# Causal attention on one Trainium2 core: the weighted sums of a step move from ahead of both halves of its scores to between them

## The chip, the cores and the metric

The kernel runs on one core of a Trainium2 (trn2) chip. The metric is the device time of one execution in microseconds (us). Five engines work from queues of their own: TensorE (PE; its weight loads are shown as PEld), VectorE (DVE), ScalarE (ACT), GpSimd (POOL) and SyncE (SP, which issues the DMAs). They are held together by semaphores that the kernel waits on explicitly.

## The reference, cut to what matters

The program is a decoder of two layers over x of shape (4, 256, 128): a state space block, a cross attention and a recurrent cell in layer 0; a causal attention, an autocorrelation attention and a mixture of experts in layer 1. The change touches the causal attention of layer 1 (16 heads of 8, rotary positions, batch 4, sequence 256):

```python
score = Q @ jnp.swapaxes(K, -1, -2) / jnp.sqrt(jnp.float16(dim))
score = score - 10000000000.0 * (1.0 - mask)      # mask: lower triangle
weights = jax.nn.softmax(score.astype(jnp.float32), axis=-1)
attn = weights @ V.astype(jnp.float32)
out = merged @ ow.astype(jnp.float32)
```

## The kernel before

The causal attention is tiled by 16 steps: batch b (4) by a group i of four heads (4), n = 4b + i. For each of them the scores are computed twice. The **row** form has queries on the partitions; VectorE takes its maximum (L1527), and every second step it turns the maxima into an offset `mneg` (L1537, L1538). The **column** form has keys on the partitions and the offset already inside the queries; ScalarE takes its exponential into `pT1` (L1151). The row form runs LAG = 3 steps ahead of the column form: the kind ("scores", u, half) issues rows of step u and columns of step u - 3, for two of the four heads per half. One half is 16 small matmuls with mask tiles (L795), then L800, L803, L806 and L810. The kind "stack" (every second step) rebuilds the queries with the offset: four matmuls (L817, L818), a wait on `mneg_ready`, four more (L823); ScalarE copies the result (L968, 128x512).

The kind **"pv"** is what moves. For step m it multiplies the values by the exponentials of all four heads (L834, L835; 16 matmuls), and ScalarE copies the sums to `oc1` (L968, 128x256). They are turned by two transposes at L769 (`turn_sums`, L766), which for step m are issued at the head of the first half of scores six steps later in u, that is one loop step after the weighted sums; VectorE then divides them by the denominators (`shares`, L1509 and L1511). Every fourth step, the kind "turn" (L844) transposes a finished batch, ScalarE copies it, and "out" (L850) projects it; VectorE adds it to x and takes its statistics (L1241, L1224 to L1227).

PSUM has eight banks: four rotate among what ScalarE reads (`act_bank`), four among what VectorE reads (`vec_bank`). Each use takes the next bank of its ring and first waits until the use four places back has been read, counted in the order in which the reader works:

```python
def act_bank(key):
    n = for_act.add(key)
    if n >= 4:
        pe.wait_ge(act_free, n - 3)
    return pbank(for_act, key)
```

A half of scores takes two banks of either ring, "stack", "pv" and "turn" take one of ScalarE's, "out" one of VectorE's. Where the two column banks of a half are neighbours in the ring, ScalarE handles both in one instruction (128x768), otherwise in two (128x384, `two_banks`).

The order of all this is one list, AORDER (L373 to L399), followed by EORDER. TensorE (L772), ScalarE (L1140), VectorE (L1516) and GpSimd (L1695) all walk through the joined list LORDER and issue their part of each kind, so the place of an entry sets its place in every queue. For steps 4 to 11 of the loop variable n, the list reads: pv of n - 2, (turn if n % 4 == 3), scores of n + 3 first half, (stack if n is odd), scores second half, (out if n % 4 == 3). In steps 12 to 15 the row form has ended or ends, and the kinds of the next attention are put between: rows5 and turn5 in 12, queries and spectra in 13, delays in 14, mix and out5 in 15. "back" (L839) takes the part of the turned sums when no row scores are left to carry them. VectorE has no entry under "pv"; nor have GpSimd and SyncE.

Of the kernel before, what the change touches and what calls it, by code (L numbers as in the profile page):

```python
# [24 lines left out]
B = 4  # L25
# [67 lines left out]
def decoder(nc, io):  # L93
    ctx = ExitStack()
    with ctx:
# [278 lines left out]
        AORDER = [("scores", 0, 0), ("scores", 0, 1), ("rows4", 1, 0), ("scores", 1, 0), ("turn4", 1, 0), ("scores", 1, 1), ("corr_vo", 0, 0)]  # L374
        AORDER += [("scores", 2, 0), ("stack", 0, 0), ("corr_vo", 1, 0), ("scores", 2, 1), ("qk", 1, 0)]
        for n in range(4 * B + 4):
            u, b, i = n + LAG, n // 4, n % 4
            if 0 <= n - 2 < 4 * B:
                AORDER.append(("pv", (n - 2) // 4, (n - 2) % 4))
            if 4 * B - 2 * LAG <= n - 3 < 4 * B:  # L380
                AORDER.append(("back", (n - 3) // 4, (n - 3) % 4))
            if n >= 4 and i == 3:
                AORDER.append(("turn", b - 1, 0))
            if u < 4 * B + LAG:
                AORDER.append(("scores", u, 0))
            if n < 4:
                AORDER.append((("lead", 1, 0), ("lead", 1, 1), ("st", 1, 0), ("st", 1, 1))[n])
            if 12 <= n < 16:
                AORDER.append((("rows5", "queries", "delays", "mix")[n - 12], 0, 0))
            if u % 2 == 0 and 4 <= u <= 4 * B:  # L390
                AORDER.append(("stack", (u - 2) // 4, (u - 2) % 4 // 2))
            if u < 4 * B + LAG:
                AORDER.append(("scores", u, 1))
            if n < 3:
                AORDER.append((("qk", 1, 1), ("av", 2, 0), ("av", 3, 0))[n])
            if n >= 4 and i == 3:
                AORDER.append(("out", b - 1, 0))
            if 12 <= n < 19:
                AORDER.append((("turn5", "spectra", "weights", "out5", "rows6", "turn6", "logits")[n - 12], 0, 0))  # L399
# [1331 lines left out]
def program(nc, arrays):  # L1731

    io = {}
    for name, a in arrays.items():
        io[name] = nc.dram_tensor("in_" + name, a.shape, mybir.dt.from_np(a.dtype), kind="ExternalInput").ap()
    for name in ("x", "ctx"):
        io[name] = io[name].rearrange("b (h p) d -> p (b h) d", p=P)
    out = nc.dram_tensor("out_rows", (B, S, D), F32, kind="ExternalOutput").ap()
    io["out"] = out.rearrange("b (h p) d -> p (b h) d", p=P)
    decoder(nc, io)  # L1740
# [98 lines left out]
```

## Time and profile before

| | before |
|---|---|
| median of 3 runs | 418.99 us (417.43 to 419.33) |
| the profiled execution's own time | 417.72 us |
| its span in the profile | 415.9 us |
| busy share of the span: PE, PEld, DVE, ACT, POOL | 86%, 54%, 61%, 53%, 21% |
| mean granted TensorE clock | 0.955 of full |

The profile comes from one execution. Its span leaves out 1.8 us of that execution's own time. Times in the rows are microseconds from the start of the span. An idle time in brackets is that of the engine just before the instruction, with what released it. A wait is put down to the engine whose work ended last, so a line of the same engine can be named for another. A busy share is a mean over stages with different limits, so the stretch of the causal attention (about 262 to 336 us) has to be read by itself.

### The profile page before, as it was taken

Reading aid. Unit: us, or ns where it says so; the run is one execution under the profiler, and the core shown is the slowest. Engines: PE = TensorE matmul, PEld = TensorE weight load, DVE = VectorE, ACT = ScalarE, POOL = GpSimd, SP = SyncE. Lnnn points to the kernel's source line nnn. Section 1 sums busy time; section 2 is a strip of 40 time slices with the busy share of each in tenths; the row PEclk is TensorE's granted clock in tenths of the full one; section 3 lists DMA queues with packets and bytes.
Section 4 is the critical chain, followed back from the end, with each engine's and each line's share of the span. In section 5 each row is a group of like instructions: output and inputs, shape, how many; then the busy total and the mean of one; then the engine's idle time right before and its main releaser. Section 6 shows DMA issues by size and latency. Waiting matters only on the chain.

```text
span 415.9 us, 8334 instructions
## 1 busy us (share of the span) xinstructions
PE 359.4 (86%) x3250; PEld 225.1 (54%) x3250; DVE 252.6 (61%) x659; ACT 222.4 (53%) x418; POOL 85.6 (21%) x127
## 2 busy tenths in 40 slices
PE   2849769889899999899989898898878888699997
PEld 1446356546566555655756545444546545356637
DVE  4957793875776554633534566847784654858361
ACT  2386456996746776676525543586664333414120
POOL 3300553034531713170102110200200020010000
PEclk9968978999999999999999998999999879879999
DMA  8400000000004000000004000000000000000000
GB/s 266 173 0 2 0 1 2 0 2 3 0 2 153 7 2 0 2 2 2 2 2 171 0 2 2 0 3 3 2 3 3 2 0 0 2 1 0 27 0 25
DMA packets 4949, 8.99 MB, mean 22 GB/s; under 512 B 432, under 2 KB 3632, under 8 KB 4656
## 3 DMA queue, kind: packets, MB, share of 16 engines
q1 hardware_dynamic: 4912, 8.48, 6.0%
q8 instruction: 26, 0.43, 0.5%
q14 instruction: 11, 0.09, 0.1%
HBM read 7.95 MB, written 0.52 MB: 20 GB/s over the span
## 4 chain that ended last, share of the span: by engine, by line
PE 63%; DVE 15%; ACT 15%; issue 4%; POOL 1%; DMA 1%; DVEq 0%; ACTq 0%; POOLq 0%
PE ps L520 6%; PE ps L650 5%; PE ps L937 4%; PE ps L917 4%; PE ps L662 4%; PE ps L919 4%; PE ps L495 3%; PE ps L510 3%; ACT regA L1151 3%; PE ps L673 2%; PE ps L730 2%; ACT regB L1095 2%; PE ps L483 2%; ACT regA L1095 2%; PE ps L795 2%
## 5 line engine op out<-in xcount | busy, mean ns | idle before, releaser
L1095 ACT ACTIVATE regA<-ps,shift,rnk 128x256 f32<-128x256 f32 x80 | 38.2, 573 | 8.8 <-PE ps L650 8.8
L1667 POOL TENSOR_TENSOR rnk<-ssq,half 128x8 f32<-128x8 f32 x24 | 40.4, 1685 | 2.0
L1527 DVE TENSOR_REDUCE regA<-ps 128x6 f32<-128x768 f32 (+1 forms) x36 | 30.7, 865 | 15.6 <-PE ps L806 15.5
L1151 ACT ACTIVATE regA<-ps 128x768 f32<-128x768 f32 (+1 forms) x41 | 25.9, 669 | 16.7 <-PE ps L810 16.5
L1652 POOL TENSOR_SCALAR rtmp<-mv 128x2 f32<-128x2 f32 x24 | 6.1, 256 | 126.2 <-DVE mv L1227 125.9
L1195 ACT ACTIVATE regA<-ps 128x512 f32<-128x512 f32 x18 | 10.7, 597 | 36.7 <-PE ps L917 36.6
L968 ACT ACTIVATE regA<-ps 128x256 f32<-128x256 f32 (+2 forms) x44 | 20.7, 506 | 13.4 <-PE ps L835 9.9
L1095 ACT ACTIVATE regB<-ps,shift,rnk 128x256 f32<-128x256 f32 x48 | 23.3, 577 | 2.9 <-PE ps L650 2.8
L1627 DVE TENSOR_TENSOR regA<-regA,ps 128x512 f32<-128x512 f32 x18 | 12.3, 686 | 17.7 <-PE ps L919 16.2
L473 PE MATMUL ps<-w_k,urow 128*128 128x128 f32 x40 | 9.4, 347 | 14.2 <-DVE urow L1233 14.0
L917 PE MATMUL ps<-uT,regB 128*128 128x512 f32 x36 | 21.3, 677 | 0.0
L919 PE MATMUL ps<-uT,regB 128*128 128x512 f32 x36 | 20.2, 644 | 0.0
L1414 DVE RECIPROCAL regA<-ps 128x256 f32<-128x256 f32 x8 | 14.1, 1757 | 9.4 <-PE ps L662 9.4
L1278 DVE TENSOR_TENSOR regA<-ps,regA 128x256 f32<-128x256 f32 x16 | 6.8, 422 | 20.3 <-PE ps L520 16.2
L650 PE MATMUL ps<-regA 64*128 64x256 f32 x128 | 17.2, 386 | 1.9 <-ACT regB L994 1.3
L650 PE MATMUL ps<-regA,regB 64*128 64x256 f32 x128 | 18.1, 402 | 0.0
L1653 POOL TENSOR_TENSOR rstd<-rtmp,half 128x2 f32<-128x2 f32 x24 | 17.4, 726 | 2.0
L968 ACT ACTIVATE regB<-ps 128x512 f32<-128x512 f32 (+1 forms) x25 | 11.7, 495 | 10.8 <-PE ps L546 4.8
L1241 DVE TENSOR_TENSOR x<-x,ps 128x256 f32<-128x256 f32 x16 | 6.6, 412 | 17.9 <-PE ps L937 9.5
L937 PEld LDWEIGHTS ps<-regB,regA 128*128 128x128 f32 x144 | 16.5, 192 | 1.5 <-issue 1.0
L520 PE MATMUL ps<-regA,regB 128*32 128x256 f32 x160 | 16.8, 382 | 0.0
L937 PE MATMUL ps<-regB,regA 128*128 128x128 f32 x144 | 16.7, 276 | 0.0
(292 smaller groups left out, 889.4 us busy)
## 6 DMA issues: line engine op xcount, KB each, us to landing
regB<-in_e SPq DMA_DIRECT2D x1, 1736.0 KB, 7.0
w_x<-in_xw SPq DMA_DIRECT2D x1, 1219.0 KB, 10.0
w_l<-in_l SPq DMA_DIRECT2D x1, 773.0 KB, 11.0
regA<-in_h SPq DMA_DIRECT2D x1, 544.0 KB, 6.2
w_m<-in_m SPq DMA_DIRECT2D x1, 530.0 KB, 6.3
w_f<-in_f SPq DMA_DIRECT2D x1, 514.5 KB, 9.9
x<-in_x SPq DMA_DIRECT2D x2, 256.0 KB, 3.6
cx<-in_ctx SPq DMA_DIRECT2D x1, 512.0 KB, 7.5
```

Of the source, the lines that this page charges most:

```text
L520: last = pe.matmul(t[32 * g:32 * g + 32, :], of[:, at:at + 32], pT[4 * c + g][:, kt, :], start=(kt == 0), stop=(kt == 3))
L650: last = pe.matmul(banks[r][:, kt % 2 * 256:(kt % 2 + 1) * 256], keys[rows, :], qT[rows, c, at:at + S], start=True, stop=True)
L662: last = pe.matmul(t[32 * g:32 * g + 32, :], weigh, pT[4 * c + g][:, kt, :], start=(kt == 0), stop=(kt == 3))
L917: pe.matmul(t, w1, uT[0][:, 2 * p:2 * p + 2, :], start=True, stop=True).then_inc(act_full, 1)
L919: pe.matmul(t, w3, uT[0][:, 2 * p:2 * p + 2, :], start=True, stop=True).then_inc(vec_full, 1)
L937: last = pe.matmul(t[:, hf * P:(hf + 1) * P], hid[:, k, at:at + P], G["w_out"][:, k * P:(k + 1) * P], start=(k == 8), stop=(k == 7))
L968: act.activation(dst, src, ACT.Copy, scale=scale).then_inc(act_free, 1)
L1095: last = act.activation(pT[n % XH][:, 2 * v + kt, :], scores[:, kt, :], ACT.Exp, bias=shift[:, 1:2], scale=rnk[:, v, 2 * b + kt, n % XH:n ...
L1151: act.activation(pT1[:, (b - LAG) % 3, g:g + of.stop - of.start, :], scores[:, :, 0:3 * P], ACT.Exp, scale=1.0 / 11.3125)\
L1527: last = vec.tensor_reduce(mx[:, b % 2, i, heads, :], scores[:, :, 0:3 * P].rearrange("p g (m k) -> p g m k", m=3), AX.X, ALU.max)
L1653: pool.tensor_tensor(dst, tmp, half[:, 0:n], ALU.pow).then_inc(done, 1)
L1667: pool.tensor_tensor(rnk[:, s, tile, :], ssq[:, s, tile, :], half[:, 0:XH], ALU.pow).then_inc(rnk_ready, 1)
```

## The change

One entry of AORDER moves. For loop steps 2 to 15, "pv" of step n - 2 stands no longer ahead of both halves of the scores of the step, but directly ahead of the second half, behind "lead", "st", "rows5", "queries", "delays", "mix" and "stack" where the step has them. For loop steps 16 and 17, which have no scores, it stays where it was. No instruction is added or taken away.

```diff
@@ -375,7 +375,7 @@
         for n in range(4 * B + 4):
             u, b, i = n + LAG, n // 4, n % 4
-            if 0 <= n - 2 < 4 * B:
+            if n >= 4 * B and n - 2 < 4 * B:
                 AORDER.append(("pv", (n - 2) // 4, (n - 2) % 4))
@@ -389,6 +389,8 @@
             if u % 2 == 0 and 4 <= u <= 4 * B:
                 AORDER.append(("stack", (u - 2) // 4, (u - 2) % 4 // 2))
+            if 2 <= n < 4 * B:
+                AORDER.append(("pv", (n - 2) // 4, (n - 2) % 4))
             if u < 4 * B + LAG:
                 AORDER.append(("scores", u, 1))
```

## Rows read from the trace of the kernel before

**Rows 1.** Head of the profile's page.
```profile
span 415.9 us, 8334 instructions
```

**Rows 2.** Busy time by stretch: us, then PE, PEld, DVE, ACT, POOL, PEclk, DMA share, GB/s.
```profile
279.00:307.00 28.00, 23.61 (x594) 13.94 (x583) 20.80 (x49) 19.37 (x39) 2.94 (x5) 1.00 0.01 2
...
327.30:330.60 3.30, 3.30 (x24) 2.55 (x24) 0.62 (x3) 1.48 (x3) 0.00 (x0) 0.51 0.03 5
```

**Rows 3.** Timeline of PE, steps 4 and 7: start, us, what, idle before and releaser.
```profile
280.74 0.41 PE L769 MATMUL ps<-w_k,regA 128*128 128x128 f32 x2 [0.41 <-DVE regA L1527]
...
289.30 0.66 PE L834 MATMUL ps<-regA,regB 128*32 128x256 f32 x8 [0.61 <-ACT regA L1151]
```

**Rows 4.** Timeline of PE, from inside step 8 to the start of step 11.
```profile
295.33 0.33 PE L795 MATMUL ps<-regA 32*32 32x256 bf16 x16
...
296.55 0.66 PE L834 MATMUL ps<-regA,regB 128*32 128x256 f32 x8 [0.61 <-ACT regA L1151]
...
297.36 0.44 PE L769 MATMUL ps<-w_k,regA 128*128 128x128 f32 x2
297.73 0.33 PE L795 MATMUL ps<-regA 32*32 32x256 bf16 x16
...
298.27 0.28 PE L817 MATMUL ps<-regA 128*128 128x256 f16 x1
...
298.71 0.39 PE L823 MATMUL ps<-regA 128*128 128x128 f16 x4
299.10 0.33 PE L795 MATMUL ps<-regA 32*32 32x256 bf16 x16
...
301.05 0.41 PE L769 MATMUL ps<-w_k,regA 128*128 128x128 f32 x2 [0.53 <-ACT regA L968]
...
303.13 0.66 PE L834 MATMUL ps<-regA,regB 128*32 128x256 f32 x8 [0.61 <-ACT regA L1151]
```

**Rows 5.** Timeline of ACT, steps 8 to 10.
```profile
295.59 1.51 ACT L1151 ACTIVATE regA<-ps 128x768 f32<-128x768 f32 x2 [0.55 <-PE ps L810]
297.56 0.39 ACT L968 ACTIVATE regA<-ps 128x256 f32<-128x256 f32 x1 [0.46 <-PE ps L835]
298.46 0.87 ACT L1151 ACTIVATE regA<-ps 128x384 f32<-128x384 f32 x2 [0.52 <-PE ps L810]
...
299.90 0.81 ACT L1151 ACTIVATE regA<-ps 128x768 f32<-128x768 f32 x1
300.67 0.39 ACT L968 ACTIVATE regA<-ps 128x256 f32<-128x256 f32 x1
```

**Rows 6.** Timeline of DVE: the end of step 4, then steps 11 and 12.
```profile
283.06 0.95 DVE L1527 TENSOR_REDUCE regA<-ps 128x6 f32<-128x768 f32 x1
...
284.25 0.20 DVE L1538 TENSOR_SCALAR regA<-regA 128x16 f16<-128x16 f32 x1
...
307.51 0.41 DVE L1241 TENSOR_TENSOR x<-x,ps 128x256 f32<-128x256 f32 x1
...
309.21 0.96 DVE L1527 TENSOR_REDUCE regA<-ps 128x6 f32<-128x768 f32 x1 [0.48 <-PE ps L806]
...
310.52 1.10 DVE L1233 TENSOR_SCALAR urow<-x,mv,rstd 128x128 f32<-128x128 f32 x4
```

**Rows 7.** Timeline of PE: turn and out of step 7.
```profile
290.11 0.44 PE L844 MATMUL ps<-w_k,regA 128*128 128x128 f32 x2
290.38 0.38 PE L769 MATMUL ps<-w_k,regA 128*128 128x128 f32 x2
...
292.98 0.71 PE L850 MATMUL ps<-regA 128*128 128x128 f32 x4
```

**Rows 8.** Timeline of PE: steps 12 to 15 with the next attention.
```profile
311.17 0.95 PE L473 MATMUL ps<-w_k,urow 128*128 128x128 f32 x4 [1.50 <-DVE urow L1233]
...
320.82 0.67 PE L884 MATMUL ps<-w_l,w_m 128*128 128x256 f32 x2 [1.09 <-DVE w_m L1565]
...
327.09 1.01 PE L893 MATMUL ps<-w_l,w_f 128*128 128x128 f32 x4 [1.90 <-DVE w_f L1590]
```

## The prediction

> **What bounds the kernel now.** I read the page's head first: the span is 415.9 us [rows 1]. The change can only move time in the causal attention, so I took that stretch apart by windows. From 279 to 307 us, where the loop runs in its steady form (steps 4 to 11), TensorE is busy 23.61 of 28.00 us and sees the full clock, 2.4 GHz (PEclk 1.00); VectorE is busy 20.80 and ScalarE 19.37 [rows 2]. No engine is full: 28.00 - 23.61 = 4.39 us of TensorE's time are gaps, and the loop is a ping-pong. TensorE's timeline shows where. Ahead of the weighted sums (L834) stand 0.61 us in steps 7, 9 and 11, each ended by ScalarE's exponential; ahead of the transposes that open a first half (L769) stand 0.41 us in step 4 and 0.53 us in step 10 [rows 3, 4]. The reader is to see that these are bank waits: the weighted sums need the bank of the step's first exponential, and the first half of the next step needs the bank of the second. The order before puts the weighted sums between a second half and the next first half, so that they cover the second exponential, and nothing covers the first one in an even step.
>
> **Unit prices**, from one steady stretch. Weighted sums 0.81 (296.55 to 297.36), turning transposes 0.37 (to 297.73), a half of scores 0.54 (to 298.27), stack 0.44 before its wait and 0.39 behind it (298.27, 298.71, 299.10) [rows 4]. An exponential starts 0.26 after its scores end (295.33, 295.59), takes 0.81, and TensorE goes on 0.15 after its end (295.59 + 0.81 = 296.40, then 296.55), or 0.34 after if fp32 transposes come next (299.90 + 0.81 = 300.71, then 301.05) [rows 4, 5]. The sums' copy starts 0.20 after them (297.36, 297.56) and takes 0.39 [rows 5]. VectorE starts its maximum 0.14 after the half's end (estimate: its scores, L806, end just before ScalarE's), needs 0.95 for it, and 1.39 until the offset is written (283.06 to 284.25 + 0.20) [rows 6]. How soon TensorE takes the offset up isn't seen in the trace before, since the stack never waited for it there; it lies between the two releases above, 0.15 and 0.34, and I take 0.25, since these weights are fp16 and load faster than the fp32 ones.
>
> **The change, part by part.** It adds no work. On ScalarE one copy per step moves from ahead of the first exponential to between the two. On VectorE, GpSimd and SyncE nothing moves; no DMA either. On TensorE 0.81 us of work per step moves past the first half (and past stack, queries, delays, mix).
>
> A pair of steps without turn and out, from the end of the last second half (0): first half 0.91, stack's front to 1.35. Its back needs the offset of the half that has just ended: 0.14 + 1.39 + 0.25 = 1.78, a **new wait** of 0.43, as the weighted sums no longer stand in between. Then 2.17, weighted sums to 2.98, second half to 3.52 (the first exponential is free at 0.91 + 0.26 + 0.81 + 0.15 = 2.13: no wait any more). The next first half turns sums whose copy now ends only at 2.98 + 0.20 + 0.39 = 3.57, so it starts at 3.91, a second new wait of 0.39. It ends at 4.82, the sums at 5.63; the second half needs its own step's first exponential, 4.82 + 0.26 + 0.81 + 0.15 = 6.04, a third new wait of 0.41, and ends at 6.58. The copy behind that exponential lets the next pair start at about 6.62. Measured before: 296.55 to 303.13, 6.58, with waits of 0.53 and 0.61. So in the plain pairs one set of waits takes the place of another: 0.0 us. Walking the same prices from step 2 on (where spreads and projections hide most of it, and the 0.41 in step 4 shrinks to about nothing) I come to the transposes of step 6 0.3 us earlier than before.
>
> **Step 7** has the turn. Its bank shifts the ring by one: the first half then needs the bank of the second exponential of step 6, started 0.26 after TensorE left it. It is free at 0.26 + 0.81 + 0.34 = 1.41 after the half, and only the turn, 0.27 (290.11 to 290.38 [rows 7]), stands in between: 1.14 us idle, where before 0.81 of weighted sums and the turn covered it. It takes the place of that step's stack wait (0.43), so net +0.86 by my walk. **Out of step 7**, 0.65 (0.71 in rows 7, less the 0.06 by which such a row overlaps the next), takes a bank of VectorE's ring, so the first half of step 8 needs the maximum of the half just before: 0.14 + 0.95 + 0.34 = 1.43, 0.8 us idle; before, the weighted sums covered it. Net +0.42, as the copy it would have waited for is done by then. Steps 9 and 10 add 0.0 together. **Steps 11 and 12** do the same again: +0.58 and +0.11 (here the exponential and the maximum are in two instructions each, and half of it suffices). VectorE then works off residual and statistics, 307.51 to 309.21 - 0.48 = 308.73, maximum and shares, 309.21 to 310.52, and the rows for turn5 [rows 6]; this queue starts with the maximum of the second half of step 11, and loses the 0.48 of slack that it had, so turn5 (311.17 [rows 8]) comes another 0.34 later. Sum to turn5: -0.3 + 0.86 + 0.42 + 0.03 + 0.58 + 0.11 + 0.34 = **+2.0 us**.
>
> From turn5 on the path is a chain through VectorE (spectra, delays, weights, mix). Between turn5 and spectra the sums only change places with queries: nothing. Those of step 14 move from ahead of delays (1.09 idle there before) to behind it, into a time in which TensorE waits for mix anyway (1.90 idle) [rows 8]: nothing. Those of step 15 were inside that cover and now stand **behind mix**, ahead of the last second half, out and out5, which are the path: +0.81 at full clock. From 327.30 to 330.60 the granted clock is 0.51, the lower level of 1.2 GHz, after that idle time [rows 2]; if the slow time lasts as long as before, the extra work costs 0.81, if it is all slow 1.62. I take 0.8. Total **+2.8 us**. The profiled execution's own 417.72 would become 420.5; the median of the runs, 1.27 above it, 418.99 would become 421.8. I forecast the latter.
>
> A page weighed against a row: an exponential of 768 columns takes 0.81 in rows 5. The Trainium skill, "ScalarE: Activation LUTs", section "Rules for kernel authors", budgets some 0.3 us per instruction and 0.83 ns per element, 0.94 here (an estimate from that page). By it each of the five waits on an exponential in the walk would be 0.13 longer, the sum +3.4; the trace has a duration, so 0.81 stands.
>
> **Rivals.** (a) *The gain arrives.* If the offset and the copy are there in time, the waits of 0.61 three times, 0.53 and 0.41 go (2.8 us) and nothing replaces them; at most all 4.39 us of idle go. With mix's 0.8 that is -2.0 to -3.6, about 416.2. For it: in the even steps both gaps now have work in them. Against it: turn and out lose their cover by plain counting of banks. It decides if the offset can be taken within 1.35 us of the half's end (it takes 1.78 by rows 6), and if ScalarE's copy ends ahead of the second half instead of behind it. Chance 0.16. (b) *Nothing measurable.* Turn and out cost half of what I say, VectorE's slack ahead of turn5 (0.48 and TensorE's 1.50 idle there [rows 6, 8]) swallows the rest, and 0.8 at mix remains: +0.5 to +1, about 419.8. Chance 0.22. (c) *The clock falls once more.* With the sums gone, TensorE's gap ahead of delays grows from 1.09 to 1.9 us, which is the length that stood before the fall at 327.3 [rows 2, 8]. A slow stretch of 3.3 us costs half of itself, 1.65, on top: +4.5, 423.5. The Trainium skill, "TensorE: Matmul & The Clock Gate", section "A second HAM failure mode: psum-queue depth-cycling", warns that short idles between groups of matmuls in a ring of banks can make the clock swing. In rows 2 it stays at 1.00 through 4.39 us of such gaps, so the trace so far speaks against it inside the loop. Chance 0.12.
>
> **How the numbers follow.** My forecast, new waits at turn and out and the sums behind mix, has 0.50. Its own range is +1.0 to +4.5 (each of some ten releases is off by up to 0.1, the slow clock adds up to 0.8, the release of the offset 0.1 each way). 0.5% is 2.1 us, about what a measurement of this kernel can tell from no change. Of the forecast's 0.50 some 0.13 falls within it, of (b) nearly all, of (a) 0.03: same 0.36, faster 0.13 + 0.01 = 0.14, slower 0.37 + 0.12 + 0.01 = 0.50. The range for 8 in 10, 417.0 to 425.0, leaves out most of (a) and the far end of (c).
>
> **What would show it.** Right, if in the profile after L769 of step 7 follows L844 after an idle of about 1.1 us, L769 of step 8 follows L850 after about 0.8 us released by L1527, L823 waits some 0.4 in steps 5 and 9, L834 never waits on an exponential, L473 (turn5) starts near 313, and L834 stands between L893 and L850 near 331. Wrong, if the idle time of TensorE in steps 4 to 11 falls under 4.4 us, or if the chain past turn5 is shorter by more than the 0.8, or if the clock's slow stretches lie elsewhere.

## The result, and the profile after

| | before, same comparison | after |
|---|---|---|
| median of 6 runs | 418.77 us (417.43 to 419.99) | 423.27 us (421.52 to 425.81) |
| ratio, 95% interval | | 1.0088 [1.0047, 1.013] |
| the profiled execution's own time | 417.72 us | 422.72 us |
| its mean granted TensorE clock | 0.955 | 0.943 |

In this comparison the kernel after is 4.5 us slower. Run 12 times more against 35 runs of before it had a median of 421.5 us, +0.9 us, and a ratio of 1.0025 [0.9988, 1.0062], which does not exclude "no change". All 18 runs together have a median of 422.3 us and a mean of 422.7; the 110 runs of before that were taken beside the experiments have 420.2 and 420.3. The forecast of 421.8 us lies between the two comparisons. The profiled pair differs by 5.0 us; the question is how much of that is the change. Ratios leave out the runs that are over 1.5% above the fastest of their kernel (three each of e3_mix and e8_after_again, the latter's profiled execution among them, and two each of e6_busy_before and e10_both), while medians and ranges hold all runs.

The head of the page after, and its row of the clock (40 slices of 10.5 us; a digit is the granted clock in tenths):

```profile
span 420.9 us, 8334 instructions
...
PEclk9859888999999999999999998999998688998999
```

The number of instructions is that of before [rows 1]; the span is 5.0 us longer. The windows of the profile after (us, then busy time of PE, PEld, DVE, ACT, POOL, the clock, DMA share, GB/s) say where to look. The first is the stretch of [rows 2]:

```profile
279.00:307.00 28.00, 23.51 (x549) 13.15 (x548) 19.27 (x46) 20.19 (x39) 2.98 (x5) 1.00 0.01 3
```
```profile
315.50:319.00 3.50, 3.50 (x24) 2.90 (x24) 0.51 (x3) 1.79 (x5) 0.00 (x0) 0.53 0.01 2
325.50:329.00 3.50, 3.50 (x23) 1.97 (x21) 1.16 (x4) 0.00 (x0) 0.00 (x0) 0.56 0.00 0
332.50:339.50 7.00, 6.94 (x49) 5.39 (x50) 2.23 (x11) 1.88 (x4) 0.94 (x2) 0.52 0.01 2
```

In the steady loop TensorE has 28.00 - 23.51 = 4.49 us of gaps where it had 4.39 [rows 2] (4.40 if the window is moved by the 2.07 us by which this execution runs later, see below): the gaps have moved and not gone. Between the loop and the end of out5 three stretches run near the lower level of 1.2 GHz, 14 us in all; before had one there (327.30 to 330.60 in [rows 2]) and its next from 337.5 to 344.5.

The times from here on count from step 0's first scores (L803 before, L805 after), because those already come 2.07 us later after (264.48 us of the span, 262.41 before), in code that the change doesn't touch. The slow stretches ahead of the loop fall at other places: the first seven slices of the clock row read 9859888 here and 9968978 before. The next fence is TensorE's timeline after, steps 5 to 12. Line numbers are two higher than before: L836 are the weighted sums, L771 the turning transposes, L846 the turn, L852 out, L825 the back of stack, L475 turn5.

```profile
286.16 0.28 PE L819 MATMUL ps<-regA 128*128 128x256 f16 x1 [0.15 <-ACT regA L1153]
...
288.70 0.41 PE L771 MATMUL ps<-w_k,regA 128*128 128x128 f32 x2 [0.26 <-ACT regA L970]
...
290.79 0.33 PE L797 MATMUL ps<-regA 32*32 32x256 bf16 x16 [0.34 <-ACT regA L1153]
291.32 0.44 PE L846 MATMUL ps<-w_k,regA 128*128 128x128 f32 x2
292.65 0.41 PE L771 MATMUL ps<-w_k,regA 128*128 128x128 f32 x2 [0.89 <-DVE regA L1529]
...
295.63 0.71 PE L852 MATMUL ps<-regA 128*128 128x128 f32 x4
297.00 0.41 PE L771 MATMUL ps<-w_k,regA 128*128 128x128 f32 x2 [0.66 <-DVE regA L1529]
...
299.62 0.44 PE L771 MATMUL ps<-w_k,regA 128*128 128x128 f32 x2
...
301.28 0.40 PE L825 MATMUL ps<-regA 128*128 128x128 f16 x4
301.61 0.66 PE L836 MATMUL ps<-regA,regB 128*32 128x256 f32 x8
...
303.28 0.41 PE L771 MATMUL ps<-w_k,regA 128*128 128x128 f32 x2 [0.26 <-ACT regA L970]
...
305.37 0.33 PE L797 MATMUL ps<-regA 32*32 32x256 bf16 x16 [0.32 <-ACT regA L1153]
305.90 0.44 PE L846 MATMUL ps<-w_k,regA 128*128 128x128 f32 x2
306.85 0.41 PE L771 MATMUL ps<-w_k,regA 128*128 128x128 f32 x2 [0.51 <-DVE regA L1529]
...
310.73 0.41 PE L771 MATMUL ps<-w_k,regA 128*128 128x128 f32 x2 [0.19 <-DVE regA L1529]
...
313.96 0.95 PE L475 MATMUL ps<-w_k,urow 128*128 128x128 f32 x4 [0.54 <-DVE urow L1235]
```

The reader is to see that no L836 has a bracket (before, L834 waited 0.61 us three times [rows 3, 4]) and that the two longest brackets stand behind the turn (0.89) and behind out (0.66). ScalarE's timeline after, with the exponential that ends the first of them and the sums' copy:

```profile
291.58 0.81 ACT L1153 ACTIVATE regA<-ps 128x768 f32<-128x768 f32 x1 [0.59 <-PE ps L812]
...
302.64 0.39 ACT L970 ACTIVATE regA<-ps 128x256 f32<-128x256 f32 x1 [0.33 <-PE ps L837]
```

and VectorE's, the maximum that ends the second, and an offset (L1540):

```profile
295.83 0.96 DVE L1529 TENSOR_REDUCE regA<-ps 128x6 f32<-128x768 f32 x1 [0.77 <-PE ps L808]
...
301.02 0.20 DVE L1540 TENSOR_SCALAR regA<-regA 128x16 f16<-128x16 f32 x1
```

Last, TensorE past turn5: queries (L531), delays (L886), mix (L895), weighted sums, out5 (L904).

```profile
315.56 1.97 PE L531 MATMUL ps<-regA,uT 128*128 128x128 f32 x8
...
324.96 0.67 PE L886 MATMUL ps<-w_l,w_m 128*128 128x256 f32 x2 [2.05 <-DVE w_m L1567]
...
332.56 1.05 PE L895 MATMUL ps<-w_l,w_f 128*128 128x128 f32 x4 [1.11 <-DVE w_f L1592]
333.54 1.10 PE L836 MATMUL ps<-regA,regB 128*32 128x256 f32 x8
...
336.79 3.29 PE L904 MATMUL ps<-regB,w_x 128*128 128x128 f32 x16
```

The weighted sums of step 15 stand behind mix and ahead of out and out5, as predicted. The idle time ahead of delays has grown from 1.09 [rows 8] to 2.05 us. The same L836 that takes 0.66 in the loop takes 1.10 here, at the clock of the third slow stretch.

In these relative times (a milestone less the first scores):

| start of | before | after | difference | gained or lost since the line above | predicted |
|---|---|---|---|---|---|
| transposes of step 6 | 24.80 | 24.22 | -0.58 | -0.58 | -0.3 |
| of step 7 | 27.97 | 28.17 | +0.20 | +0.78 | +0.86 |
| of step 8 | 32.02 | 32.52 | +0.50 | +0.30 | +0.42 |
| of step 10 | 38.64 | 38.80 | +0.16 | -0.34 | +0.03 (to step 10) |
| of step 11 | 41.81 | 42.37 | +0.56 | +0.40 | +0.58 |
| of step 12 | 45.76 | 46.25 | +0.49 | -0.07 | +0.11 |
| turn5 | 48.76 | 49.48 | +0.72 | +0.23 | +0.34 |
| delays | 58.41 | 60.48 | +2.07 | +1.35 | 0 |
| mix | 64.68 | 68.08 | +3.40 | +1.33 | 0 |
| out5 | 67.40 | 72.31 | +4.91 | +1.51 | +0.8 |

Up to turn5 the clock is 1.00 in both, and the differences are those of the order. At the transposes of a step the kernel after has its sums, 0.81 us, still to do; the column of gains and losses is free of that from step 7 to step 12, and the work is the same again at turn5, so +0.72 there is the loop's whole cost. Behind it, part of each difference is clock.

### The profile page after: what moved, and what is told of

It is laid out like the page before. It is cut to its first block, busy times and chain, and to the rows that moved or that the text cites. A ratio compares the mean times of both kernels' runs of the same rounds, so it can differ in the third digit from the quotient of the medians.

```text
span 420.9 us, 8334 instructions
## 1 busy us (share of the span) xinstructions
PE 363.2 (86%) x3250; PEld 225.2 (54%) x3250; DVE 252.7 (60%) x659; ACT 223.6 (53%) x418; POOL 86.1 (20%) x127
## 4 chain that ended last, share of the span: by engine, by line
PE 63%; DVE 15%; ACT 15%; issue 4%; DMA 2%; SPq 0%; POOL 0%; ACTq 0%; DVEq 0%
PE ps L522 6%; PE ps L652 5%; PE ps L939 4%; PE ps L919 4%; PE ps L664 4%; PE ps L921 3%; PE ps L497 3%; PE ps L512 3%; ACT regA L1153 2%; DMA cx<-in_ctx 2%; PE ps L675 2%; PE ps L732 2%; PE ps L797 2%; DVE regA L1329 2%; ACT regB L1097 2%
## 5 line engine op out<-in xcount | busy, mean ns | idle before, releaser
L475 PE MATMUL ps<-w_k,urow 128*128 128x128 f32 x40 | 9.0, 333 | 11.9 <-DVE urow L1235 11.7
L497 PE MATMUL ps<-w_x,uT 128*128 128x512 f32 x32 | 16.9, 659 | 0.6 <-DVE uT L1408 0.6
```

What stands on the lines that cost most here:

```text
L497: pe.matmul(t, (uT[0] if s else cnT)[:, tile // 2, tile % 2 * P:(tile % 2 + 1) * P], w, start=True, stop=True)\
```

## The experiments

Each was timed in 12 runs, the last in 6, and is compared with runs of before that were taken beside it. The 110 runs of before spread from 417.1 to 423.3 us, with mean granted clocks of 0.939 to 0.959. Through them goes a straight line of time against clock: 420.3 us at 0.950, and 3.0 us less for each 0.01 more of clock. "Off the line" is by how much a kernel's runs lie above it on average (the runs that its ratio counts), known to 0.2 to 0.3 us. For e11_mix_busy and e12_memset, most of whose clocks are higher than any of before, the line is drawn on. "Turn5" is its start after step 0's first scores, "mix to out5" the time between these two starts, both of the profiled execution.

| kernel | median, us (range) | ratio to before, 95% | off the line, us | turn5 | mix to out5 |
|---|---|---|---|---|---|
| before | | | 0 | 48.76 | 2.72 |
| e8_after_again | 421.50 (418.33 to 425.94) | 1.0025 [0.9988, 1.0062] | +1.6 | 51.08 | 4.07 |
| e1_loop | 421.89 (421.02 to 425.96) | 1.0068 [1.0035, 1.01] | +1.7 | 49.79 | 2.94 |
| e2_tail | 418.68 (416.79 to 422.09) | 0.9989 [0.9961, 1.0017] | -0.1 | 48.17 | 4.40 |
| e3_mix | 421.44 (417.85 to 425.19) | 1.0013 [0.9977, 1.005] | +0.3 | 48.77 | 4.40 |
| e4_select | 419.88 (417.76 to 423.21) | 1.0014 [0.9976, 1.0052] | +0.4 | 49.03 | 1.69 |
| e5_turn | 419.01 (416.18 to 421.42) | 0.9972 [0.9936, 1.0008] | +0.1 | 48.28 | 4.40 |
| e6_busy_before | 418.68 (414.10 to 421.48) | 0.9948 [0.9906, 0.9991] | -1.0 | 48.77 | 1.70 |
| e7_busy_after | 419.59 (417.65 to 422.64) | 0.9988 [0.9951, 1.0026] | +1.8 | 49.48 | 2.40 |
| e9_out | 420.68 (418.60 to 424.02) | 1.0018 [0.9989, 1.0047] | +1.4 | 50.53 | 2.49 |
| e10_both | 418.62 (415.00 to 421.33) | 0.9955 [0.9925, 0.9984] | 0.0 | 52.99 | 1.69 |
| e11_mix_busy | 417.44 (414.17 to 419.75) | 0.9929 [0.9894, 0.9964] | +0.9 | 48.78 | 2.39 |
| e12_memset | 413.58 (410.57 to 416.53) | 0.9852 [0.9801, 0.9903] | -1.9 | 47.88 | 1.69 |

The theory to be tested is that of the prediction: the loop loses at turn and at out, and the sums of step 15 cost their length behind mix. The rivals are that the clock alone made the difference, and that the loop neither gains nor loses.

**e1_loop: the move in steps 2 to 11 alone**

```diff
-            if 0 <= n - 2 < 4 * B:
+            if 0 <= n - 2 < 4 * B and not (2 <= n < 12):
                 AORDER.append(("pv", (n - 2) // 4, (n - 2) % 4))
...
+            if 2 <= n < 12:
+                AORDER.append(("pv", (n - 2) // 4, (n - 2) % 4))
             if u < 4 * B + LAG:
                 AORDER.append(("scores", u, 1))
```

> Only the weighted sums of loop steps 2 to 11 move between the halves; those of steps 12 to 15 stay ahead of both halves. Theory 1 (waits in the loop, as predicted): +2.0 us against the kernel before, of which the 0.8 behind mix is gone. Theory 2 (the clock): the loop alone costs what the profile after shows up to turn5, +0.7 us, and the rest of the +3.7 to +4.5 measured comes from slow TensorE stretches around queries, delays and mix, so this kernel is within 1 us of the kernel before. In the profile, turn5 (L475) under both: +0.7 to +2.0 against the start of step 0.

Measured: 1.0068, with turn5 at 49.79, 1.03 later than before. Its milestones are those of after up to step 11. At step 12, whose sums stand ahead again as in before, it opens at 46.79 against 45.76: at equal work the move in steps 2 to 11 costs 1.03 us, and step 12's own move gives 0.31 of it back by turn5 (49.79 to 49.48). In the whole time the kernel lies 2.9 us above before by its ratio and 1.7 at equal clock, so it is slower than "within 1 us", which the theory of the clock had wanted, and the interval excludes both that and a gain.

**e2_tail: steps 12 to 15 alone**, the same edit with `12 <= n < 16`.

> Only the weighted sums of steps 12 to 15 move. Theory 1: +0.8 us (the sums of step 15 behind mix), all else equal. Theory 2: the gap ahead of delays grows from 1.09 to about 2 us, the clock falls there, and the stretch from spectra to out5 becomes 2 to 3.5 us longer than before, so +2 to +3.5 us.

Measured: 0.9989, no difference; turn5 at 48.17, 0.59 *earlier*. TensorE's timeline shows the gain in step 12: the idle time ahead of turn5 is 0.54 instead of 1.50 [rows 8]. The sums no longer stand ahead of the first half there, so VectorE's maximum of it starts 0.56 earlier (46.24 for 46.80), right behind the statistics: its 0.48 us of idle time [rows 6] has gone, and it comes to turn5's rows earlier. Behind mix it gives this back: mix to out5 takes 4.40 instead of 2.72. The rows that theory 2 expected are in this profile: the idle time ahead of delays is 2.05, the clock is 0.51 from 321.00 to 324.50, right behind the start of delays at 320.50, and turn5 to out5 is 2.8 us longer than before. The +2 to +3.5 us of time that it expected from them is not there (0.9989).

**e3_mix: step 15 alone**, the same edit with `n == 15`.

> Only the weighted sums of step 15 move behind mix; the gap ahead of delays stays 1.09 us and the one ahead of mix grows from 1.90 to 2.7 us. Theory 1: +0.8 us, up to +1.6 if all of the sums run at the lower clock. Theory 2: the same +0.8 to +1.6, since the clock falls at mix in the kernel before too; the difference between this run and the one with steps 12 to 15 moved is the price of the gap ahead of delays (theory 1: 0, theory 2: 1 to 2 us).

Measured: 1.0013 [0.9977, 1.005], inconclusive for a cost of 0.8 us (0.19%). Its profile shows something else. Up to turn5 its order is that of before, and so are its milestones (48.77); but right there the clock fell, in this window of it:

```profile
313.00:317.00 4.00, 4.00 (x36) 2.13 (x35) 1.36 (x5) 1.59 (x4) 0.00 (x0) 0.50 0.01 2
```

so queries come at 52.61 instead of 51.32 and delays at 61.28 instead of 58.41. Before has the clock at 1.00 in that place. The same instructions in the same order get a slow stretch in one execution and none in another: a slow stretch in a single profile isn't evidence for a cause in the order. It takes several profiles of either kind, which are counted below under "The clock".

**e4_select: the move where neither turn nor out is near** (steps 2 to 6, 9 and 10)

```diff
+            if n in (2, 3, 4, 5, 6, 9, 10):
+                AORDER.append(("pv", (n - 2) // 4, (n - 2) % 4))
```

> The sums move between the halves in steps 2 to 6, 9 and 10, and stay ahead of both halves in steps 7, 8 and 11 (where turn and out stand) and from 12 on. Theory 1: the +0.9 and +0.4 of steps 7 and 8 and the +0.6 of step 11 don't arise, and the gain of 0.3 to 0.6 us up to step 6 is kept: -0.3 to -1 us against before. Theory 2: the same or nothing, since the gain is smaller than the spread that the clock makes; within 1 us of before.

Measured: 1.0014, and turn5 at 49.03, 0.27 later. Step 7, again in the old order and so with its sums done, opens at 28.15, against 27.97 before: what looked like -0.58 at step 6 was 0.81 of sums not yet done, and a loss of some 0.2. It stays at that (+0.21 at step 8, +0.24 at step 11). From step 8 to step 11 it takes 9.82 us where before takes 9.79: with the old order at both ends, moving the sums of steps 9 and 10 wins nothing. So the plain steps alone bring no gain, against the 0.3 to 1 us expected, and leaving out the costly ones, steps 7, 8 and 11, saves only their loss.

**e5_turn: the change, with the turn of steps 7 and 11 behind the first half instead of ahead of it**

```diff
-            if n >= 4 and i == 3:
+            if n >= 12 and i == 3:
                 AORDER.append(("turn", b - 1, 0))
             if u < 4 * B + LAG:
                 AORDER.append(("scores", u, 0))
+            if n in (7, 11):
+                AORDER.append(("turn", b - 1, 0))
```

> The changed kernel with turn of steps 7 and 11 issued behind the first half of the scores instead of ahead of it, so that its bank no longer shifts the ring under that half. Theory 1 (turn's bank makes the first half wait for the exponential of the second half just issued): the idle of 0.89 us ahead of L771 in step 7 and of 0.51 in step 11 falls to the 0.25 or so of a plain step, and turn5 comes 0.5 to 0.9 us earlier than the 49.48 us after step 0's scores of the changed kernel. A rival (the wait is that of the turned sums' copy or of VectorE and would be there without turn): the idle stays at 0.5 to 0.9 and turn5 where it was. Time: 0.5 to 0.9 us less than the changed kernel under theory 1.

Measured: 0.9972 [0.9936, 1.0008]; turn5 at 48.28, 0.48 earlier than before and 1.20 earlier than after, more than the 0.5 to 0.9 expected. TensorE's timeline of this kernel, step 7 and the head of step 8 (L848 is the turn, L773 the transposes):

```profile
289.89 0.44 PE L773 MATMUL ps<-w_k,regA 128*128 128x128 f32 x2
...
291.11 0.41 PE L848 MATMUL ps<-w_k,regA 128*128 128x128 f32 x2 [0.24 <-DVE regA L1531]
...
294.81 0.41 PE L773 MATMUL ps<-w_k,regA 128*128 128x128 f32 x2 [0.66 <-DVE regA L1531]
```

The 0.89 ahead of step 7's transposes is gone; 0.24 stands ahead of the turn instead, while step 8 keeps its 0.66. In step 7 the row of the kernel after named VectorE, whose maximum had ended last. But moving the turn shifts only ScalarE's ring of banks, and the wait went with it: it was the exponential's bank, as counted. The first cost is shown by undoing it.

**e6_busy_before and e7_busy_after: TensorE kept busy in its idle time ahead of delays and mix**, in the kernel before and in the one after. The added matmuls multiply tables into the bank that the next real matmul overwrites; they compute nothing that is used.

```diff
+            def keep_busy(t, count):
+                for _ in range(count):
+                    pe.matmul(t, KH["ident"], KH["selq1"], start=True, stop=True)
...
                     t = vec_bank(("corr", p))
+                    keep_busy(t, (4, 4)[p])
                     pe.wait_ge(prod_ready, p + 1)
...
-                    pe.wait_ge(mbd_ready, p + 1)
                     t = act_bank(("mix", p))
+                    keep_busy(t, (7, 14)[p])
+                    pe.wait_ge(mbd_ready, p + 1)
```

(e7: 8 and 4, 10 and 14.)

> The kernel before with matmuls whose result is overwritten (128x512, fp16, 0.21 us each at full clock) put into TensorE's idle time ahead of delays (4), mix (7), and of the same two in the second pair of batches (4 and 14). They compute nothing that is used. Clock theory: TensorE's idle there makes the clock fall behind it, so the slow stretches after mix vanish, the mean granted clock rises above 0.955 and the time falls by 2 to 6 us. Rival (the falls don't hang on these gaps): clock and time stay within 1 us.

> The changed kernel with the same idle time filled: 8 such matmuls ahead of delays, 10 ahead of mix, 4 and 14 in the second pair. They compute nothing that is used. Clock theory: the changed kernel loses more than waits because its gap ahead of delays is twice as long; with the gaps filled, the distance to the kernel before with its gaps filled is the waits alone, +1.0 to +1.5 us. Theory 1 (waits alone from the start): the distance is the same +2 to +3 us as without filling.

Measured: 0.9948 [0.9906, 0.9991] and 0.9988 [0.9951, 1.0026]. The median of e6 is 1.9 us under that of before, where 2 to 6 was expected; the mean of its clocks is 0.954 against 0.950 (above 0.955 was expected), their median 0.951 in both. Two windows of e7, from ahead of delays to past out5:

```profile
318.00:327.00 9.00, 8.69 (x88) 5.31 (x82) 4.50 (x14) 2.80 (x6) 0.00 (x0) 1.00 0.01 2
327.00:341.00 14.00, 12.12 (x131) 7.95 (x128) 7.99 (x39) 5.74 (x15) 2.87 (x6) 1.00 0.01 1
```

The clock is 1.00 in the stretch in which the kernel after had its second and third slow stretches, and e6 keeps it from the loop to past 339 us. The first slow stretch of after, at queries, is in e7 too (0.57 from 314.00 to 318.00), where nothing was filled. At the full clock the cost behind mix can be read. TensorE in e6 (L774 the filling, L899 mix, L908 out5):

```profile
327.51 1.69 PE L774 MATMUL ps<-regA 128*128 128x512 f16 x7 [0.26 <-ACT regA L974]
329.16 0.71 PE L899 MATMUL ps<-w_l,w_f 128*128 128x128 f32 x4
...
330.86 1.95 PE L908 MATMUL ps<-regB,w_x 128*128 128x128 f32 x16
```

and in e7 (L901 mix, L840 the weighted sums, L910 out5):

```profile
330.28 0.61 PE L901 MATMUL ps<-w_l,w_f 128*128 128x128 f32 x4
330.82 0.66 PE L840 MATMUL ps<-regA,regB 128*32 128x256 f32 x8
...
332.68 1.95 PE L910 MATMUL ps<-regB,w_x 128*128 128x128 f32 x16
```

From mix to out5 pass 1.70 us without the sums and 2.40 with them: **+0.70**, the term priced at 0.81. Two kernels without filling whose clock is full there show +0.80 (e9 2.49, e4 1.69). Where the clock is low that stretch took 4.07 to 4.40 with the sums (after, e2, e3, e5, e8) and 2.72 and 2.94 without (before, e1): there the term is 1.1 to 1.7 us.

In the whole time e7 lies 0.9 us above e6 by the medians and 1.6 by the means, about the 1.0 to 1.5 expected, but 2.8 at equal clock. And e6, whose order is that of before, is 1.0 us off the line. So equal mean clock doesn't make two kernels fully comparable: the line is that of before, and presumably it matters where in a kernel the slow time falls.

**e8_after_again: the kernel after, unchanged**, to see how far its profile repeats.

> The changed kernel once more, for its distance to the kernel before on this chip and for a second profile. Both theories: +2.5 to +4.5 us. Clock theory: at the same mean granted clock the distance is only 1.0 to 1.5 us, and the step times up to turn5 repeat within 0.1 us while those from turn5 on differ from the first profile by up to 3 us. Theory 1: the distance at equal clock is the whole distance.

Measured: 1.0025 [0.9988, 1.0062], less than both theories expected; by the clock of the run, among others, 425.9 us at 0.94 (2 runs), 421.25 at 0.951 (2), 419.7 at 0.959 (3). Before has 422.85 at 0.943 (14), 420.36 at 0.951 (34) and 417.68 at 0.959 (6). One and the same kernel thus spreads over 7 us with its clock, about 3 us per 0.01. The clock of its profiled execution, one of the slowest at 425.89 us, fell inside the loop, where before and the first profile of after had 1.00:

```profile
292.00:296.00 4.00, 4.00 (x70) 2.07 (x72) 1.36 (x4) 1.67 (x4) 0.00 (x0) 0.57 0.01 4
```

and lost 1.5 us there that the first profile after didn't lose (turn5 51.08). The step times up to turn5 were expected to repeat within 0.1 us; they do within 0.14 up to step 7 and are off by 1.6 from step 8 on.

**e9_out: e5_turn, and out of step 7 behind the first half of step 8**

```diff
+            if n == 8:
+                AORDER.append(("out", 0, 0))
...
-            if n >= 4 and i == 3:
+            if n >= 8 and i == 3:
                 AORDER.append(("out", b - 1, 0))
```

> The kernel with turn moved (e5), and out of step 7 issued behind the first half of the scores of step 8 instead of ahead of it. Theory 1 (out's bank makes the first half of step 8 wait for VectorE's maximum of the half just issued): the idle of 0.66 us ahead of the transposes of step 8 falls to about 0.1, and all later steps up to turn5 come 0.4 to 0.7 us earlier than in e5 (turn5 at 47.6 to 47.9 us after step 0's scores instead of 48.28). Rival (VectorE is the bound around step 8, since residual and statistics only move): the idle returns in step 9 and turn5 stays at 48.3. Time: 0 to 0.7 us less than e5, under what the runs can tell.

Measured: 1.0018 [0.9989, 1.0047]. Step 8 opens at 30.73 instead of 31.76 (e5), but without out's work; at equal work, at the start of step 9, e9 is 0.40 ahead (33.99 for 34.39). The 0.66 behind out went, and its net cost, priced at 0.42, is shown by undoing it. But step 10 opens at 39.24 instead of 38.05, and turn5 at 50.53 instead of the 47.6 to 47.9 expected. TensorE, VectorE and GpSimd in e9 at that place:

```profile
300.56 0.40 PE L829 MATMUL ps<-regA 128*128 128x128 f16 x4 [1.61 <-DVE regA L1544]
```
```profile
298.74 1.77 DVE L1544 TENSOR_SCALAR regA<-regA 128x16 f16<-128x16 f32 x1
```
```profile
298.65 1.80 POOL L1708 MEMSET w_x<- 128x2048 f32 x1
```

The offset, 0.20 us in every other step, takes 1.77 us, from just behind the start of GpSimd's clearing of a tile (298.65) to its end (300.45); the back of stack waits 1.61 for it. The clearing runs behind out's statistics, and in the new place it meets the offset. In the kernel after it had just missed it (298.98 to 300.78, the offset at 301.02).

The wait is not all that was lost. About 2 us behind its end the clock fell:

```profile
302.50:306.00 3.50, 3.44 (x66) 1.51 (x66) 2.19 (x5) 1.97 (x3) 0.00 (x0) 0.51 0.00 0
```

From step 10 to step 11 e9 takes 3.73 us, e5 2.62. So 1.6 us of turn5's delay against e5 is the step with the wait and 1.1 the slow stretch behind it.

**e10_both: e9_out, step 15's sums left ahead of mix, and the filling** (8 and 4, 4 and 14 matmuls in the places of e6)

```diff
-            if n >= 4 * B and n - 2 < 4 * B:
+            if (n >= 4 * B or n == 15) and n - 2 < 4 * B:
                 AORDER.append(("pv", (n - 2) // 4, (n - 2) % 4))
...
-            if 2 <= n < 4 * B:
+            if 2 <= n < 15:
```

> e9 with the sums of step 15 left ahead of mix and TensorE's idle time filled (8 overwritten matmuls ahead of delays, 4 ahead of mix, 4 and 14 in the second pair; they compute nothing that is used). If both theories hold, turn5 is at 47.6 to 48.3, mix to out5 takes 1.7 us at full clock as in e6, and the time is 3 to 5 us under the kernel before (ratio 0.988 to 0.993). If the fill only shifts where the clock falls, the gain is that of e5 alone, 1 to 2 us.

Measured: 0.9955 [0.9925, 0.9984] where 0.988 to 0.993 was expected, mix to out5 1.69, and the same collision: the offset of step 9 takes 1.77 again. Here too the clock falls behind the wait (0.51 from 304.50 to 311.50). Its turn5, 52.99, holds this and another 1.5 us from a slow stretch in the first steps.

**e11_mix_busy: e6_busy_before with step 15's sums behind mix**, and 11 matmuls instead of 7 in the room they leave.

> The kernel before with the fill of e6, and the sums of step 15 alone moved behind mix, with 11 instead of 7 overwritten matmuls ahead of mix, so that TensorE is as busy there as in e6. Theory (the sums of step 15 lie on the path): from mix to out5 2.4 to 2.5 us instead of 1.70 in e6, everything ahead of mix at the same times as in e6 within 0.1, time +0.8 us against e6. Rival (they are hidden behind ScalarE's copy of mix or VectorE): mix to out5 stays at 1.7 to 1.9.

Measured: 0.9929 [0.9894, 0.9964], against 0.9948 [0.9906, 0.9991] of e6. Mix to out5 takes 2.39, the 0.70 more of e7, in the order of before: the term has the same size by a second pair, and the rival that it is hidden falls. The whole time isn't 0.8 us above e6, as expected, but 1.2 below it by the medians, with intervals that overlap, and 1.9 above it at equal clock, more than the term; it settles nothing.

**e12_memset: e10_both with the clearing moved to the first steps**

```diff
                 if kind == "lead":
...
+                    if i == 1:
+                        after(pool.memset(place, 0.0))
+                        pool.sem_inc(place_zero, 1)
                 elif kind == "out":
                     norm_root(5, b)
                     if b == 0:
-                        after(pool.memset(place, 0.0))
-                        pool.sem_inc(place_zero, 1)
```

> The kernel of e10_both with one thing more: GpSimd's clearing of its 128x2048 tile (1.80 us long) moves from behind out of batch 0 to the first lead of the loop, some 30 us earlier. Lock theory: in e9_out and e10_both the writing of the offset by VectorE took 1.77 us instead of 0.20 because it fell into that clearing. So it takes 0.20 again at every step, the stack's back half no longer waits 1.6 us for it, turn5 comes 47.6 to 48.0 us after the first scores of step 0 where the clock is full (50.5 in e9_out), the execution is about 1.5 us shorter than e10_both where the clock is alike, and the ratio to the kernel before is 0.988 to 0.993. Rival: the long offset comes from the moved out (VectorE's queue in step 8, or its tile's reader). Then it stays near 1.8 us, turn5 stays at 50 or later, and the ratio is that of e10_both, 0.995. As in e10_both, matmuls whose product is overwritten at once fill TensorE's idle time ahead of delays, mix and out5; they compute nothing that is used.

Measured: 413.58 us, 0.9852 [0.9801, 0.9903], 6.1 us under before, more than expected (0.988 to 0.993). GpSimd, VectorE and TensorE of this kernel:

```profile
268.99 1.81 POOL L1712 MEMSET w_x<- 128x2048 f32 x1
```
```profile
296.88 0.20 DVE L1550 TENSOR_SCALAR regA<-regA 128x16 f16<-128x16 f32 x1
```
```profile
297.13 0.40 PE L833 MATMUL ps<-regA 128*128 128x128 f16 x4 [0.16 <-DVE regA L1550]
```

The offset takes 0.20 again, the wait is 0.16, turn5 comes at 47.88: the clearing held the offset up, and the rival, that the moved out did, falls. Step 10 to step 11 takes 2.63 again. The time fell by 5.0 us against e10_both (4.3 by the two ratios), not by 1.5. At equal clock it is 1.2 to 3.2 (0.959: 416.53, one run, to 417.73; 0.963: 414.31, one run, to 417.49, one run; 0.967: 413.46 to 415.73), and the rest goes with a higher clock (median 0.967 to 0.957 of e10). That the slow stretch behind the wait is in both profiles with the wait (e9, e10), and at that place in no other, fits the wait as its cause; two profiles don't prove it.

## Why the prediction was right, and where it was off

**The loop, mechanism.** Right at the places it named. The waits of 0.61 on the exponential went (the second half now waits 0.34 for its step's own, 0.41 predicted); the turn's bank (0.89, or 1.06 with the turn counted at 0.27 as in the prediction, which said 1.14) and out's bank (0.66, or 0.72, said 0.8) stand in their stead, and e5 and e9 take each away by moving that one entry. Rival (a), the gain, is refuted by e1 alone: 1.0068. Rival (b) had turn and out at half their price and the rest swallowed by VectorE's slack: the four steps with them (7, 8, 11, 12) lost 1.41 of the 1.97 us predicted, and the way from step 12 to turn5 lost another 0.23 instead of swallowing any.

**The loop, size.** It said +2.0 to turn5 and +0.72 was measured. The step that was mis-sized is "in the plain pairs one set of waits takes the place of another: 0.0 us". The plain pair of steps 9 and 10 takes 305.90 - 299.62 = 6.28 us after, against 6.58 both predicted and measured before. Of the 0.30, 0.12 is the offset: its row ends at 301.22 and L825 starts at 301.28, 0.06 later, where the prediction took 0.25, between two releases that ScalarE's work had shown (0.19 less; the maximum and the offset took 0.08 more than priced). 0.06 is the back of stack (0.33 for 0.39), 0.07 the copy (starts 0.22 after the sums, taken up 0.25 after its end, instead of 0.20 and 0.34), the rest the exponential's release and rounding. The release of 0.34 was seen on a wait of fp32 transposes for an exponential, and taken over for waits on a copy and on the turn's bank, where it is 0.25 and 0.26. These hundredths count twice up to step 10 and lower step 7, 8, 11, 12 and turn5 by 0.08 to 0.18 each; that is the whole difference of 1.3. The expected 0.4 ahead of L825 in steps 5 and 9 became 0.1, with 0.15 ahead of L819 for a bank that the walk hadn't counted. The exponential of 768 columns took 0.81 again in the rows after. The Trainium skill, "ScalarE: Activation LUTs", section "Rules for kernel authors", gives its budget for an instruction whose bias is a pointer operand; L1151 passes no bias, so the 0.94 that the prediction estimated from it was not the price of this instruction.

**Steps 11, 12 and turn5.** +0.40, -0.07 and +0.23 for +0.58, +0.11 and +0.34. Step 12's own move turned out to be a gain by turn5, 0.31 (e1 against after) to 0.59 (e2 against before), which the prediction's walk had not named as one: with the sums behind the first half, the maxima that VectorE must work off ahead of turn5's rows start earlier.

**Step 14's sums, "nothing".** Right for the work; the idle time ahead of delays grew to 2.05, as rival (c) had said (1.9).

**Step 15's sums behind mix, +0.8.** Right: +0.70 at the full clock in two pairs (e6 and e7, e6 and e11), +0.80 in a third (e4 and e9). In the profiled pair it was +1.51, close to the 1.62 named for the case that all of it is slow.

**The clock.** The forecast wanted the slow stretches where they were, and named other places as what would make it wrong. That step missed: after has one at 315.50, ahead of which nothing had been foreseen, one right at delays (325.50), where rival (c) had it, and a longer one at mix. Of the 4.91 us between the two profiles from the first scores to out5, 0.72 and 0.70 are the order, which leaves 3.5 for them. Is rival (c) true then? The fourteen profiles of this case, one execution each, can be counted for it, though only after the fact.

- *At delays.* TensorE stands idle 2.05 us ahead of it, unfilled, in five (after, e2, e5, e8, e9). In four of them a slow stretch begins within 1.2 us of the start of delays; e5 has none. It stands idle 1.09 us in four (before, e1, e3, e4), and the idle time is filled in five (e6, e7, e10, e11, e12): none of these nine has one there. This speaks for rival (c) at this place.
- *At mix.* A slow stretch begins within 1 us of mix in seven of the nine unfilled profiles (all but e4 and e9), before's among them, and in none of the five filled ones.
- *At queries.* One begins within 2.5 us behind turn5 in all four profiles whose loop is that of after (after, e1, e7, e8), and in two others (e3, e4) of the ten. e3 has the order of before up to there, so the order alone doesn't decide it. No rival had foreseen this place.

Against a cost in the whole time stands e2: it has the longer gap and the fall at delays, and is no slower than before (0.9989). So the longer gap is the likely cause of the fall at delays, but not a shown one, and what such a fall costs a typical run stays open. The Trainium skill, "TensorE: Matmul & The Clock Gate", section "A second HAM failure mode: psum-queue depth-cycling", warns of swings from short idles in a ring of banks; inside the loop one of the executions of after did fall (e8) and one did not, e9 and e10 fell behind a wait of 1.6 and 1.7 us, and no run here separates the ring's short gaps from other causes.

**The whole.** The order costs 0.72 + 0.70 = 1.4 us at the full clock, where 2.8 was predicted. At equal clock 15 runs of after (the first six and nine of e8) lie 1.7 us above the line of before, which fits. The means of all runs lie 2.4 us apart (422.7 and 420.3), and the 0.7 that is left goes with a mean clock of 0.948 against 0.950: five of the 18 runs of after are at 0.94 or below, two of the 110 of before. So the total of +2.8 landed near what the runs show by luck, because two misses went against each other: the loop's waits were sized too high, and the clock was taken to stay where it was. Open remains how much of the slow time the change brings.

## What to carry to other kernels

Where engines hand buffers around in a ring, filling one gap moves the wait to the next entry that shifts the ring: walk every entry that takes a buffer (the turn, out), as these decide, and then move those entries too (here that brought turn5 from 0.72 us behind the kernel before to 0.48 ahead of it; the whole time, 0.9972 [0.9936, 1.0008], cannot tell so little). Compare orders where the same work is done: a milestone that leaves a piece out shows a gain that isn't there. Before judging half a per cent, list the clock of every run, since the kernel before alone spreads by 6 us; comparing at the same clock takes out most of that, though not all (e6). A slow stretch is judged by counting over many profiles, not by one pair. A release time holds for its pair of engines and its kind of consumer only: 0.06 and 0.34 us both stood in this one loop.

## What the hardware showed that was not expected

**A small VectorE instruction held up by GpSimd.** The offset, 128x16, from one tile to another, takes 0.20 or 0.21 us in all steps of before and after, and 1.77 us where it starts 0.09 us behind a GpSimd memset of 128x2048 fp32 (1.80 us), in e9 and e10; with the memset elsewhere (e12) 0.20 again. The two tiles have nothing to do with each other. The Trainium skill, "SBUF — State Buffer", section "Who interferes with whom", says that VectorE's two-port modes, which `tensor_scalar` can enter, and GpSimd share a pair of ports as an exclusive lock, which the first to issue keeps for its whole instruction. The trace agrees: VectorE's instruction ended within 0.1 us of the memset's end. In which mode the instruction ran, no run here shows. Inside the same clearing in before (296.33 to 298.13), VectorE's maxima (1.01 us for two) and L1537 (0.17 us) take their usual time. In before the offset starts 0.09 us ahead of the memset's end (298.04 to 298.13), in after 0.24 behind it, so a shift of a few tenths elsewhere decides over 1.6 us, and in e9 and e10 over a slow stretch behind it.

**The slow stretches move between executions of one order**, and matmuls whose result is thrown away can pay: e6 adds 29 matmuls to the kernel before and takes 0.9948 [0.9906, 0.9991] of its time, e11 with 33 takes 0.9929 [0.9894, 0.9964]. By which of the four filled places, and whether by a higher clock or by where the slow time falls, wasn't separated.
